# Causal attention: narrow score rows of several heads share a bank, masks in fp32r, key evictions one a slot

### What does this kernel compute?

```python
q, k, v = heads(h @ Wq.T), heads(h @ Wk.T), heads(h @ Wv.T)   # 16 heads of 8
q, k = _apply_rope(q, k, cos, sin)
scores = jnp.einsum('bhqd,bhkd->bhqk', q, k) / math.sqrt(HEAD_DIM)
mask = jnp.triu(jnp.full((S, S), -jnp.inf, dtype=scores.dtype), k=1)
probs = jax.nn.softmax(scores + mask[None, None], axis=-1)
out = jnp.einsum('bhqk,bhkd->bhqd', probs, v)
return out.transpose(0, 2, 1, 3).reshape(B, S, DIM) @ Wo.T
```

### Which lines change?

A unit may now be several heads. By query, tile 0 of all four heads is one unit, tile 1 of two heads is one, and tiles 2 and 3 stay one head each; by key the mirror of it: 11 units in a group in place of 16. Such a unit is one bank, one maximum or one exponential, and one mask product whose mask is broadcast over the heads; by query it is also one score product, by key one product for each head. The masks and their identity are held in fp32r and not in bf16. The four evictions that spread a group's stacked keys over `kG` are done in four consecutive slots and not in one. `LAG` goes from 24 to 16 slots, and the places of the other work in the slots are set anew.

```diff
     nc.vector.scalar_tensor_tensor(y, t, 1.5, y, ALU.add, ALU.mult).then_inc(sem, 1)
-UNITS = A_HEADS * TILES
 GROUPS = A_HEADS // 4
+ROWS = [(0, 0, 4), (1, 0, 2), (1, 2, 2)] + [(j, hh, 1) for j in (2, 3) for hh in range(4)]
+KEYED = [(k, hh, 1) for k in (0, 1) for hh in range(4)] + [(2, 0, 2), (2, 2, 2), (3, 0, 4)]
+ENDS = [4, 8, 10, 11]
+PER = len(ROWS)
+UNITS = GROUPS * PER
 NU = BATCH * UNITS
 NG = BATCH * GROUPS
-PER = 4 * TILES
-LAG = PER + 8
-A_SLOTS = range(-66, NU + 60)
+LAG = PER + 5
+A_SLOTS = range(-48, NU + 48)
 def batch_at(s, off):
...
     return g if r == 0 and 0 <= g < NG else None
-H_AT, Q_AT, QR_AT, K_AT, KR_AT, V_AT = -53, -49, -47, -45, -43, -35
-STACKQ_AT, STACKK_AT, STACK2_AT, TURN_AT, BACK_AT = -11, -9, 18, 46, 52
+H_AT, Q_AT, QR_AT, K_AT, KR_AT, V_AT = -39, -34, -32, -31, -29, -24
+STACKQ_AT, STACKK_AT, STACK2_AT, TURN_AT, BACK_AT = -8, -6, 13, 31, 37
+WEIGH_AFTER = 1
 Q_HOMES, K_HOMES = 2, 3
-Y_AT, YT_AT, H2_AT = 103, 108, 118
+Y_AT, YT_AT, H2_AT = 75, 78, 87
 def gen_order():
...
         sel_raw = sb("sel_raw", [P, 20, P])
         sel = sb("sel", [P, 20, P], f32r)
         one = sb("one", [P, 1])
+        mask_r = sb("mask_r", [P, 3 * P], f32r)
+        causal_mask, causal_keys, ident_r = mask_r[:, 0:P], mask_r[:, P:2 * P], mask_r[:, 2 * P:3 * P]
         rows = sb("rows", [DEPTH, 3 * P + 2 * FF])
         stats = sb("stats", [P, TILES, 6])
...
             last.then_inc(mod_p, 1)
             pe.wait_ge(mod_d, 5)
             pe.wait_ge(rot_w, 4)
-            pe.wait_ge(sel_d, 1)
+            pe.wait_ge(sel_d, 2)
             pe.wait_ge(vec_e, VECS)
             pe.wait_ge(wo_d, 1)
             pe.wait_ge(clear_d, 3)
...
             def scores(u):
                 gr, i = divmod(u, PER)
-                j, hh = divmod(i, 4)
+                j, hh, n = ROWS[i]
                 if i == 0:
                     pe.wait_ge(g_act, GEN_ACT["stackk", gr] + 1)
                 need(pe, max_d, u - 2)
                 pe.sem_inc(pe_passed, 1)
-                bank, width = tm[u % 3], (j + 1) * P
-                nc.tensor.matmul(bank[:, 0:width], qG[:, gr % Q_HOMES, j * P:width], kG[:, gr % K_HOMES, hh, 0:width], start=True, stop=False)
-                nc.tensor.matmul(bank[:, j * P:width], ident_bf, causal_mask, start=False, stop=True).then_inc(tm_full, 1)
+                width = (j + 1) * P
+                bank = tm[u % 3][:, 0:n * width].rearrange("p (h w) -> p h w", h=n)
+                nc.tensor.matmul(bank, qG[:, gr % Q_HOMES, j * P:width], kG[:, gr % K_HOMES, hh:hh + n, 0:width], start=True, stop=False)
+                nc.tensor.matmul(bank[:, :, j * P:width], ident_r, causal_mask.rearrange("p (o k) -> p o k", o=1).broadcast_to(
+                    [P, n, P]), start=False, stop=True).then_inc(tm_full, 1)
             def scores_by_key(u):
                 gr, i = divmod(u, PER)
-                k, hh = divmod(i, 4)
+                k, hh, n = KEYED[i]
                 if i == 0:
                     pe.wait_ge(g_act, GEN_ACT["stack2", gr] + 1)
                 need(pe, exp_d, u - 1)
                 pe.sem_inc(pe_passed, 1)
-                bank, width = km[u % 2], TOKENS - k * P
-                nc.tensor.matmul(bank[:, 0:width], kG[:, gr % K_HOMES, hh, k * P:(k + 1) * P], q2[:, gr % 2, k * P:TOKENS],
-                                 start=True, stop=False)
-                nc.tensor.matmul(bank[:, 0:P], ident_bf, causal_keys, start=False, stop=True).then_inc(km_full, 1)
+                width = TOKENS - k * P
+                bank = km[u % 2][:, 0:n * width].rearrange("p (h w) -> p h w", h=n)
+                for m in range(n):
+                    nc.tensor.matmul(bank[:, m, :], kG[:, gr % K_HOMES, hh + m, k * P:(k + 1) * P], q2[:, gr % 2, k * P:TOKENS],
+                                     start=(m == 0), stop=False)
+                nc.tensor.matmul(bank[:, :, 0:P], ident_r, causal_keys.rearrange("p (o k) -> p o k", o=1).broadcast_to(
+                    [P, n, P]), start=False, stop=True).then_inc(km_full, 1)
             def weigh(gr, k):
                 b, g = divmod(gr, GROUPS)
-                pe.wait_ge(exp_d, PER * gr + 4 * k + 4)
+                pe.wait_ge(exp_d, PER * gr + ENDS[k])
                 if k == 0:
                     need(pe, o_out, gr)
                 if k == 0 and g == 0:
...
                     scores(s)
                 if 0 <= s - LAG < NU:
                     scores_by_key(s - LAG)
-                gr, i = divmod(s - LAG - 6, PER)
-                if i % 4 == 0 and 0 <= gr < NG:
-                    weigh(gr, i // 4)
+                for k in range(TILES):
+                    gr = group_at(s, LAG + ENDS[k] + WEIGH_AFTER)
+                    if gr is not None:
+                        weigh(gr, k)
         @block.scalar
         def _(act):
...
             nc.scalar.activation(cT[:, :], tm[1][:, 0:BATCH], ACT.Silu).then_inc(silu_d, 1)
             act.wait_ge(loaded, NLOAD)
             nc.scalar.activation(sel[:, :, :], sel_raw[:, :, :], ACT.Copy).then_inc(sel_d, 1)
+            nc.scalar.activation(mask_r[:, :], masks[:, 2 * KEYS:2 * KEYS + 3 * P], ACT.Copy).then_inc(sel_d, 1)
             act.wait_ge(wo_p, 1)
             nc.scalar.activation(wo_rows[:, :, :], tm[0][:, :].rearrange("p (i f) -> p i f", i=4), ACT.Copy).then_inc(wo_d, 1)
             act.wait_ge(clear_d, 3)
...
                 if gr is not None:
                     bank = filled("stackq", gr)
                     nc.scalar.activation(qG[:, gr % Q_HOMES, :], bank[:, :], ACT.Copy).then_inc(g_act, 1)
-                gr = group_at(s, STACKK_AT + 1)
-                if gr is not None:
-                    bank = filled("stackk", gr)
-                    if gr < K_HOMES:
-                        act.wait_ge(clear_k, gr + 1)
-                    for hh in range(4):
+                for hh in range(4):
+                    gr = group_at(s, STACKK_AT + 1 + hh)
+                    if gr is not None:
+                        bank = filled("stackk", gr)
+                        if gr < K_HOMES:
+                            act.wait_ge(clear_k, gr + 1)
                         r = slice(32 * hh, 32 * hh + 32)
                         last = nc.scalar.activation(kG[r, gr % K_HOMES, hh, :], bank[r, :], ACT.Identity, bias=one[r, 0:1])
-                    last.then_inc(g_act, 1)
+                        if hh == 3:
+                            last.then_inc(g_act, 1)
                 gr = group_at(s, STACK2_AT + 1)
                 if gr is not None:
                     bank = filled("stack2", gr)
...
                         if b >= 2:
                             act.wait_ge(g_fill, GEN["stack2", GROUPS * (b - 1) - 1] + 1)
                         nc.scalar.activation(qk_hi[:, b % 2, c, :], rot1[:, c, :], ACT.Copy).then_inc(hi_d, 1)
-                gr = group_at(s, LAG + 19)
+                gr = group_at(s, LAG + PER + WEIGH_AFTER + 1)
                 if gr is not None:
                     act.wait_ge(w_done, 4 * gr + 4)
                     if gr >= 2:
...
                 u = s - LAG
                 if 0 <= u < NU:
                     gr, i = divmod(u, PER)
-                    k, hh = divmod(i, 4)
+                    k, hh, n = KEYED[i]
                     if hh == 0:
                         need(act, w_done, 4 * gr + k - 2)
                     act.wait_ge(km_full, u + 1)
                     width = TOKENS - k * P
-                    nc.scalar.activation(probT[:, (4 * gr + k) % 3, hh, 0:width], km[u % 2][:, 0:width],
-                                         ACT.Exp).then_inc(exp_d, 1)
+                    nc.scalar.activation(probT[:, (4 * gr + k) % 3, hh:hh + n, 0:width],
+                                         km[u % 2][:, 0:n * width].rearrange("p (h w) -> p h w", h=n), ACT.Exp).then_inc(exp_d, 1)
         @block.gpsimd
         def _(pool):
...
                 return gbank(name, k)
             for s in A_SLOTS:
-                b = batch_at(s, -63)
+                b = batch_at(s, -46)
                 if b is not None:
                     if b:
                         dve.wait_ge(g_act, GEN_ACT["h", b - 1] + 1)
                     nc.vector.tensor_copy(ahead_mod[:, :].rearrange("p (m o) -> p m o", o=1),
                                           mod[:, 0:2, b:b + 1]).then_inc(ahead_d, 1)
                 for part in range(5):
-                    b = batch_at(s, -66 + 2 * part)
+                    b = batch_at(s, -48 + 2 * part)
                     if b is not None:
                         norm("h", b, part)
                 for c, r, off in ((0, 0, Q_AT), (0, 1, QR_AT), (1, 0, K_AT), (1, 1, KR_AT)):
...
                     dve.wait_ge(g_dve, GEN_DVE["yt", b] + 1)
                     dve.sem_inc(passed, 1)
                 for part in range(5):
-                    b = batch_at(s, 109 + part)
+                    b = batch_at(s, 79 + part)
                     if b is not None:
                         norm("h2", b, part)
                 if 0 <= s < NU:
```

(14 more changed lines are left out.)

### Where does the old version spend its time?

The page is one execution under the profiler, slowest core; times in us unless marked ns, Lnnn a source line. Parts: engine busy times, 40 slices in busy tenths (PEclk is TensorE's granted clock), DMA queues, the critical chain, the costliest instruction groups (busy, mean ns, idle before and its releaser), DMA issues. The chain is left out here.

```text
span 3908.0 us, 148870 instructions
## 1 busy us (share of the span) xinstructions
PE 3681.3 (94%) x64802; PEld 2759.5 (71%) x64802; DVE 3122.8 (80%) x5087; ACT 2478.4 (63%) x4014; POOL 2312.1 (59%) x1367
## 2 busy tenths in 40 slices
PE   6888888679999999999999999999999999999996
PEld 4555555367777777777777777777777777777774
DVE  4454444299998899999989999988899998889893
ACT  3555555357676666676666667666667676666664
POOL 1000010177777777777777777776777777777772
PEclk9999998799999999999999999999999999999998
DMA  1000000112222222222222222221222222222112
GB/s 55 4 4 4 4 4 4 41 45 55 53 61 55 59 61 56 55 56 66 58 56 53 55 53 67 58 55 48 55 64 64 55 53 53 56 60 56 51 51 69
DMA packets 123005, 188.89 MB, mean 48 GB/s; under 512 B 25054, under 2 KB 44278, under 8 KB 122108
## 3 DMA queue, kind: packets, MB, share of 16 engines
q1 hardware_dynamic: 122364, 179.36, 17.0%
HBM read 24.08 MB, written 4.19 MB: 7 GB/s over the span
## 5 line engine op out<-in xcount | busy, mean ns | idle before, releaser
L1294 POOL TENSOR_TENSOR rc<-rc,rnorm 128x1024 f32<-128x1024 f32 x384 | 731.8, 1906 | 392.1 <-DVE rnorm L172 375.0
L1288 POOL TENSOR_TENSOR rc<-rc,rs 128x1024 f32<-128x1024 f32 x384 | 911.0, 2372 | 7.2 <-DVE rs L1353 3.6
L1329 POOL TENSOR_TENSOR prob_b<-prob_b,rinv 128x1024 f32<-128x1024 f32 x192 | 365.5, 1904 | 354.9 <-DVE rinv L1434 354.9
L1347 DVE TENSOR_TENSOR rc<-proj,rope_b 128x1024 f32<-128x1024 f32 x384 | 465.5, 1212 | 85.3 <-ACT squares L1151 84.3
L724 DVE TENSOR_REDUCE negmax<-tm 128x1 f32<-128x384 f32 (+3 forms) x512 | 247.5, 489 | 344.9 <-PE tm L416 335.8
L1151 ACT ACTIVATE squares<-proj 128x1024 f32<-128x1024 f32 x384 | 392.6, 1022 | 175.3 <-PE proj L903 171.7
L994 PEld LDWEIGHTS ring<-pT,vmoved 64*64 64x64 f32 x18432 | 379.6, 135 | 135.0 <-issue 135.0
L1353 DVE TENSOR_TENSOR rs<-proj,rope_b 128x1024 f32<-128x1024 f32 x384 | 465.9, 1213 | 0.0
L1361 DVE TENSOR_REDUCE sums<-squares 128x16 f32<-128x1024 f32 x384 | 463.8, 1208 | 0.0
L940 PEld LDWEIGHTS ring<-ident,rc 128*128 128x128 f32 x3072 | 359.5, 141 | 141.4 <-issue 43.6
L940 PE MATMUL ring<-ident,rc 128*128 128x128 f32 x3072 | 425.9, 276 | 15.6 <-POOL rc L1294 12.2
(11 more groups left out here) (171 smaller groups left out, 8472.0 us busy)
## 6 DMA issues: line engine op xcount, KB each, us to landing
vmoved<-vown SPq DMA_DIRECT2D x576, 128.0 KB
vmoved<-vown SPq DMA_DIRECT2D x192, 192.0 KB
vmoved<-vown SPq DMA_DIRECT2D x576, 64.0 KB
wqkv_raw<-in_L_ffn_Wqkv SPq DMA_DIRECT2D x40, 192.0 KB, 3.0
wo<-in_L_ffn_Wo SPq DMA_DIRECT2D x6, 512.0 KB, 5.1
x_attended<-xtok SPq DMA_DIRECT2D x8, 256.0 KB, 2.0
xtok_c<-x_attended SPq DMA_DIRECT2D x8, 256.0 KB, 4.2
out<-xtok_c SPq DMA_DIRECT2D x8, 256.0 KB, 3.3
```

Of the source, the lines that this page charges most:

```text
L1288: nc.gpsimd.tensor_tensor(rc[:, k % 2, c, :], rc[:, k % 2, c, :], rs[:, c, :], ALU.add).then_inc(add_done, 1)
L1294: nc.gpsimd.tensor_tensor(dst, dst, rnorm[:, k % 2, c * HEADS:(c + 1) * HEADS].rearrange("p (h o) -> p h o", o=1).broadcast_to([P, HEADS, ...
L1329: nc.gpsimd.tensor_tensor(pr, pr, rinv[:, :, :].rearrange("p q (s o) -> p q s o", o=1).broadcast_to([P, PAIRS, 2, KEYS]), ALU.mult).then_i ...
L1347: nc.vector.tensor_tensor(rc[:, k % 2, c, :].rearrange("p (h d) -> p h d", h=HEADS), proj[c][:, :].rearrange("p (h d) -> p h d", h=HEADS), ...
```

### What were the times without the change?

| | |
|---|---|
| time, median of 3 runs | 3918.51 us (3902.11 to 3930.37) |
| the profiled execution, its own time | 3909.73 us |
| its span | 3908.0 us |
| TensorE matmul, weight load busy | 3681.3, 2759.5 us |
| VectorE, ScalarE, GpSimd busy | 3122.8, 2478.4, 2312.1 us |
| 0 to 730 us, mostly part A: TensorE busy in each 100 us from 30 us on | 81.10, 90.02, 87.27, 89.97, 87.36, 89.94, 89.20 us |
| ScalarE busy in the same stretches | 51.41, 52.85, 54.91, 52.41, 54.57, 53.19, 53.89 us |

### Did it help?

New time over old: 0.9767, so faster.

The changed kernel takes 3825.9 us (median of 4 runs, 3819.3 to 3833.8) against 3918.3 before: 92 us less, ratio 0.9767, 95% interval 0.974 to 0.9794. Its profiled execution took 3833.8 us by its own time, with a span of 3832.0 us; that pair of executions lies 76 us apart (3908.0 and 3832.0), less than the medians do.

The account below looks back on a forecast made before the run. TensorE was taken to bound the causal half: 1.6 + 0.9 - 0.4 = 2.1 us a group, times 32 is 67 us, plus a few us from lead-in and drain, about 70 us less: 3848 us, range 3797 to 3896.

Parts of the forecast that it names:

- TensorE sets the pace in the causal half: Causal half, about 740 of 3908 us: TensorE busy 87 to 90 us of 100, 22.7 us a group, 32 groups.
- the 2 us a group for the clock: Causal half: at granted clock 0.91, about 9% of the time, 2 us a group, is lost to 1.2 GHz stretches.
- The pause behind the four key evictions: Keyed product waiting on exponentials behind ScalarE's evictions: spreading them over four slots saves 1.6 of 2.45 us a group.
- Shorter pauses would give clock back: TensorE, causal half: short waits in place of a long one return 0.9 us a group.
- The fp32r masks would cost 0.4 us a group: TensorE's mask products: 22 units at 0.15 us against 32 at 0.09 us, 0.4 us more a group.
- ten vanished pairs: TensorE, causal half: columns stay as they were and only ten pairs a group vanish; 22 units against 32.
- A few us from a shorter lead-in and drain: Start and end of the causal half: a few us saved, on top of 67 us.
- The way to a slower kernel: Narrow fp32r masks, 16 a group, take 0.15 us more each, 77 us in all; ends near 3935 us; slower 0.07.

### Why was the prediction right on the total and wrong in its parts?

The forecast was 70 us less, 3848 us; measured were 92 us less, 3826 us, inside the range. The main cause of the gain is that TensorE's clock no longer falls to 1.2 GHz in nearly every group of four heads: the granted clock rose from 0.91 to 0.98, which by half of the time at 1.2 GHz is 1.54 of the 2.73 us that a group became shorter. Filling TensorE's pause in the kernel before with products that nobody reads raised the clock to 1.00 and saved 38 us, with ScalarE's evictions as they were. It gave 1.45 us a group where that way of counting says 1.93; by the same share the clock's part in the change is about 1.2 us a group (an estimate). Second come the fewer, wider products, 0.91 us a group: with one product and one mask a head again, and everything else as changed, the group took 19.63 us and not 18.72. The waits themselves gave 0.38 us.

- TensorE sets the pace in the causal half: right. VectorE and ScalarE are busy for 48 and 54% of the steady part before (the 31 groups between the first and the last pass that adds the negated maxima). What their shorter lists of maxima and exponentials were worth by themselves was not run. A group was put at 22.7 us and takes 21.45 on average; only the 2 us a group for the clock leaned on it, and 9% of 21.45 is 1.9.
- The pause behind the four key evictions would shrink by 1.6 us a group because they were spread: this step failed. The wait of the keyed product for its exponential went (74.4 to 1.9 us over the steady part), but 41.1 us of new waits came, of general banks held by the evictions that now last four slots; in all 0.38 us a group were saved. And the spreading was not what the changed kernel needed: with the evictions back in one slot it took 3809.5 us, 0.4% less by the ratios. Spread alone, in the kernel before with its 16 slots a group, they saved 75 us. The spreading and the rest of the change each bring the clock back by themselves (0.99 with either), and the two gains do not add up. Whether the pause became shorter by the wider units themselves or by the other work that the new places put beside the evictions was not separated.
- Shorter pauses would give clock back, 0.9 us a group: the mechanism was right and the term too small, 1.2 to 1.54 us by the two estimates above. In the kernel before, 8 of the 9 pauses of 2.1 to 2.75 us between 190 and 370 us came with a stretch at 1.2 GHz, at their end or within 2 us behind it, and so did 27 of the 30 of 2.1 us or more in the whole steady part. In the changed kernel the 2.35 us pause does, once in four groups, and among the shorter ones a single one of 1.78 us. The page "TensorE: Matmul & The Clock Gate" of the Trainium skill, section "HAM oscillation — how this bites in real kernels", tells of a kernel that waits 3 to 5 us for data in every iteration and pays for the fallen clock in every one. The kernel before pays in the same way, but behind waits that are mostly shorter, 2.1 to 2.8 us once a group, at a clock of 0.91.
- The fp32r masks would cost 0.4 us a group: this step failed. With bf16 masks the changed kernel took 3831.7 us, ratio 0.9796 (0.9782 to 0.9811), and with fp32r masks 3834.5 us, ratio 0.9783 (0.9768 to 0.9799). The figure came from comparing the two 512-column products that stack the queries or keys with a score product and its mask, and these pairs differ in what stands around them as well as in type.
- Fewer products counted only as ten vanished pairs, as a small offset to the cost of the masks, on the ground that the columns stay: this term was missing, 0.91 us. What vanished is ten masks and five score products a group. In the kernel with one product a head, products of 128 columns follow each other at 0.11 us and not at the 0.053 us of their columns. The section "Back-to-back issue gap" of the same page of the Trainium skill says that in a stream of weight loads and products the spacing is set by both, about 81 ns for 128 columns; the measured 110 ns for fp32r is above that, and the trace decides.
- A few us from a shorter lead-in and drain: the drain is 3 us shorter (the last projection of the causal half starts 22.4 us behind the last pass, before 25.7), the lead-in 2 to 4 us longer, so nothing is left of the term.
- The way to a slower kernel, narrow fp32r products at several times their columns: it did not come. The narrow fp32r mask behind a 384-column product took 0.06 us to the next start (408.05 to 408.11 us). Nor does its 3935 us follow from its terms: 77 us on top of 3918 with waits that only move are 3995.

So the total was nearer than its terms, and that was luck: a pause saving that was too large stood against a mask cost that was not there, a clock term that was too small and a product term that was missing.

### What carries over to other kernels?

Where the engines walk one list of slots together, a pause of TensorE costs twice: its own length and the clock behind it. Look at the length of the longest recurring pause beside the granted clock, not at the sum of the waits; to price the clock by itself, fill the pause with idle products and time it (here 1.45 us a group, where half of the time at 1.2 GHz said 1.93). When work that holds a bank is spread out, ask who fills that bank next: the wait may only change its name. And count products as well as columns when they are narrow: one mask broadcast over four heads was cheaper than four, at the same columns.

### What was not expected of the hardware?

The products that a pause slows down need not be the first ones behind it. In the kernel before, the pause of 2.75 us ends at 413.94 us, the products up to 415.8 us run at full pace, and then comes a stretch at 1.2 GHz (granted clock 0.51), in which a 512-column score product takes 0.77 us in place of 0.47. Over the 27 such stretches of the steady part the start lies between 1.7 us ahead of the pause's end and 2.0 us behind it.

```profile
415.80:419.20 3.40, 3.40 (x16) 2.69 (x16) 0.99 (x3) 0.98 (x2) 0.00 (x0) 0.51 0.02 5
```

```profile
415.46 0.47 PE L415 MATMUL tm<-kG,qG 128*128 128x512 f32 x1
...
418.04 0.77 PE L415 MATMUL tm<-kG,qG 128*128 128x512 f32 x1
```

And the length of a pause alone does not tell whether the clock falls. Of the seven pauses of 2.10 us in the kernel before, four came with a stretch at 1.2 GHz. With the evictions spread alone in the kernel before, four of the six pauses of 1.65 us were; in the changed kernel one of the seven of 1.8 us was.
